# A recurrence of 256 steps with side work between them: the side work dealt out over eight steps, the cell state in PSUM

## The diff under test

It moves pieces of the side work to other steps, cuts the adjacency's way into two halves, and puts the cell state CC into PSUM bank 7, which the recurrence does not use otherwise. y is normalised in steps 4 and 5, one tile each. adjs is made in steps 5 and 6, one half each; each half has two transposes on PE (s = 6 into PB[5], s = 7 into PB[4]) and two evictions of 128 columns on ACT. The biases are added in step 2, ahead of the input products, and so open the accumulation. One of the two bn_stats moves from step 6 to step 1. The load of the next adjacency waits for the second half.

```diff
-            CC = sb("CC", [P, B, 2], where=rec)
...
+        CC = PB[7][:, 0:2 * B].rearrange("p (b k) -> p b k", k=2)
...
-                    sp.wait_ge(a_scaled, G + 1)
+                    sp.wait_ge(a_scaled, G * 2 + 2)
...
             def biases(k):
+
                 for q in range(3):
                     o = g_bank[k][:, 0:STEPS * B] if q == 2 else io_v[k][:, q, :]
-                    mm(o, brow[:, q, :], ones3[:], start=False, stop=False, skip_group_check=True)
+                    mm(o, brow[:, q, :], ones3[:], start=(q != 1), stop=False, skip_group_check=True)
+
+            def x_gate(k, q):
+                o = g_bank[k][:, 0:STEPS * B] if q == 2 else io_v[k][:, q, :]
+                mm(o, us[:, q, :], xbuf[:], start=False, stop=False, skip_group_check=True)
...
-                        if s == 7:
+                        if s == 2:
                             biases(1 - k)
-                        if s == 6:
-                            pe.wait_ge(a_scaled, G + 1)
+                        if s in (6, 7):
+                            n = s - 6
+                            pe.wait_ge(a_scaled, G * 2 + (n + 1))
                             for c in range(2):
-                                for n in range(2):
-                                    m = tr(PB[6][:, c * T + n * P:c * T + (n + 1) * P], adjs[:, n, c * P:(c + 1) * P], ident)
+                                m = tr(PB[5 - n][:, (2 + c) * P:(3 + c) * P], adjs[:, n, c * P:(c + 1) * P], ident)
                             m.then_inc(aT_ps, 1)
...
                         if s in (6, 7):
-                            c = s - 6
-                            act.wait_ge(aT_ps, G + 1)
+                            n = s - 6
+                            act.wait_ge(aT_ps, G * 2 + (n + 1))
                             av(junk[:, 0:1], ident[:, 0:1], ACT.Copy)
-                            av(adjT[:, bass.ds(G, 1), c, :].rearrange("p o n -> p (o n)"), PB[6][:, c * T:(c + 1) * T], ACT.Copy,
-                               scale=dinv[:, c:c + 1]).then_inc(adjT_ready, 1)
+                            for c in range(2):
+                                a = av(adjT[:, bass.ds(G, 1), c, n * P:(n + 1) * P].rearrange("p o n -> p (o n)"), PB[5 - n][:, (2 + c) * P:(3 + c) * P], ACT.Copy,
+                                       scale=dinv[:, c:c + 1])
+                            a.then_inc(adjT_ready, 1)
...
                     h_scaled_add(G, 1).then_inc(x2_ready, 1)
+                    v.bn_stats(st_x[:, 0, :], x_tile(2))
...
-                    y_norm(G)
+                    y_norm_tile(0)
                 if s == 5:
+                    y_norm_tile(1).then_inc(y_ready, 1)
                     dve.wait_ge(diag_ready, G + 1)
-                    for c in range(2):
-                        ins = v.tensor_scalar(adjs[:, c, :], adjn[k][:, c, :], dinv[:, c:c + 1], None, ALU.mult)
-                    ins.then_inc(a_scaled, 1)
+                if s in (5, 6):
+                    c = s - 5
+                    v.tensor_scalar(adjs[:, c, :], adjn[k][:, c, :], dinv[:, c:c + 1], None, ALU.mult).then_inc(a_scaled, 1)
                 if s == 6:
-                    for i in range(2):
-                        ins = v.bn_stats(st_x[:, i, :], x_tile(i + 2))
-                    ins.then_inc(x_stats, 1)
+                    v.bn_stats(st_x[:, 1, :], x_tile(3)).then_inc(x_stats, 1)
...
-                        v.tensor_tensor_scan(scan_flat(CC[:]), scan_flat(S[:, 0]), scan_flat(GC[:]), 0.0, ALU.mult, ALU.add).then_inc(cell_ready, 1)
+                        v.tensor_tensor_scan(scan_flat(CC), scan_flat(S[:, 0]), scan_flat(GC[:]), 0.0, ALU.mult, ALU.add).then_inc(cell_ready, 1)
```

More of the change, by code:

```diff
@@ L563, in x_transpose @@
                 m.then_inc(xT_ps, 1)
-            def x_gate(k, q):
-                o = g_bank[k][:, 0:STEPS * B] if q == 2 else io_v[k][:, q, :]
-                mm(o, us[:, q, :], xbuf[:], start=(q != 1), stop=False, skip_group_check=True)
             def biases(k):
@@ L579, in _ @@
             pe.wait_ge(xbuf_ready, 1)
+            biases(0)
             for q in (0, 1, 2):
                 x_gate(0, q)
-            biases(0)
             pe.wait_ge(state_ready, 3)
@@ L1036, in _, with y_norm_tile @@
             dve.wait_ge(xT_ps, 1)
+            def y_norm_tile(i):
+                return v.tensor_scalar(ys[:, i, :], x2s[:, i, :], mv_y[:, i, 0:1], rs_y[:, i:i + 1], ALU.subtract, ALU.mult)
             def y_norm(G):
-                for i in range(2):
-                    ins = v.tensor_scalar(ys[:, i, :], x2s[:, i, :], mv_y[:, i, 0:1], rs_y[:, i:i + 1], ALU.subtract, ALU.mult)
-                ins.then_inc(y_ready, 1)
+                y_norm_tile(0)
+                y_norm_tile(1).then_inc(y_ready, 1)
             def h_scaled_add(G, i):
```

## The program it belongs to

```python
x = x + _L0_gnn_ref(_layernorm(x), adj, ...)   # graph convolution over the first 25 nodes, 5 groups
x = x + _L0_ffn_ref(_layernorm(x), ...)        # recurrence over the 256 tokens
x = x + _L1_gnn_ref(_layernorm(x), adj, ...)   # normalised adjacency of 256 nodes, times x, times W
x = x + _L1_ffn_ref(_layernorm(x), ...)        # 8 experts, the best 2 of them for each token
```

```python
i_t = sigmoid(xi_t + h @ V_i)
g_t = tanh(xg_t + h @ V_c)
o_t = sigmoid(xo_t + h @ V_o)
c_new = h * c + i_t * g_t
h_new = o_t * tanh(c_new)
```

## Baseline

| | us |
|---|---|
| median of 3 runs | 1124.53 |
| profiled execution | 1126.91 |
| its span in the trace | 1125.1 |
| PE busy | 942.1 (84%) |
| DVE busy | 805.4 (72%) |
| ACT busy | 557.3 (50%) |
| POOL busy | 167.4 (15%) |

### One profiled run, no edit

One profiled execution on the slowest core, in us unless ns is written; L12 is line 12 of the kernel. 1 busy time (PEld: TensorE's weight loads), 2 busy tenths in 40 slices (PEclk: granted clock), 3 DMA queues, 4 the chain that ended last, 5 costly groups with the idle time before them and its releaser, 6 DMA issues.

```text
span 1125.1 us, 21842 instructions
## 1 busy us (share of the span) xinstructions
PE 942.1 (84%) x6990; PEld 643.4 (57%) x6990; DVE 805.4 (72%) x2993; ACT 557.3 (50%) x1568; POOL 167.4 (15%) x309
## 2 busy tenths in 40 slices
PE   0976777777777777777747999999999999999998
PEld 0754444444444444444425776667677766776765
DVE  4355777777777777777735778877777888777785
ACT  1233444444444444444414666666666666666664
POOL 5501111111111111111111001111010111100000
PEclk9995555555555555555557999999999999999999
DMA  7900111011111111111020000000000000000000
GB/s 203 163 3 20 39 38 37 28 34 36 37 37 33 37 37 37 32 33 33 28 70 19 1 29 29 28 28 28 0 28 28 28 28 28 28 16 12 9 9 19
DMA packets 58323, 39.70 MB, mean 35 GB/s; under 512 B 4191, under 2 KB 57636, under 8 KB 58276
## 3 DMA queue, kind: packets, MB, share of 16 engines
q1 hardware_dynamic: 55971, 36.83, 12.3%
q0 software_dynamic: 656, 2.11, 0.6%
q10 hardware_dynamic: 1674, 0.49, 0.2%
HBM read 26.12 MB, written 13.30 MB: 35 GB/s over the span
## 4 chain that ended last, share of the span: by engine, by line
PE 53%; DVE 27%; ACT 12%; issue 6%; DMA 2%; POOL 0%; SPq 0%; DVEq 0%; POOLq 0%
PE pb L680 13%; PE pb L699 12%; PE pb L594 9%; DVE CC L1111 6%; ACT tanh_c L831 5%; DVE h L1113 4%; ACT S L827 4%; DVE glo L1214 3%; PE pb L626 3%; PE pb L642 3%; PE pb L687 3%; DVE Gw L1210 2%; DVE ys L1040 2%; ACT GC L829 2%; PE pb L653 2%
## 5 line engine op out<-in xcount | busy, mean ns | idle before, releaser
L594 PEld LDWEIGHTS pb<-h,vp 128*128 128x128 bf16 x3840 | 142.2, 106 | 214.0 <-DVE h L1113 211.5
L594 PE MATMUL pb<-h,vp 128*128 128x32 f16 x3840 | 170.3, 191 | 94.0 <-DVE h L1113 86.0
L891 ACT ACTIVATE Gl<-pb,vcols 128x512 f32<-128x512 f32 x256 | 162.3, 685 | 144.8 <-PE pb L680 144.8
L1210 DVE TENSOR_TENSOR Gw<-Gl,pb 128x1024 f32<-128x1024 f32 x128 | 155.8, 1217 | 103.1 <-PE pb L687 92.6
L1214 DVE TENSOR_TENSOR glo<-Gw,ghi 128x1024 fp32r<-128x1024 f32 x128 | 157.7, 1232 | 0.0
L827 ACT ACTIVATE S<-pb 128x64 f32<-128x64 f32 x256 | 58.2, 227 | 162.4 <-PE pb L594 162.4
L871 ACT ACTIVATE ghi<-Gw 128x1024 fp32r<-128x1024 f32 x128 | 135.1, 1055 | 1.7 <-DVE Gw L1210 1.7
L568 PE MATMUL pb<-xbuf,us 128*128 128x256 f32 x198 | 118.2, 703 | 0.6 <-ACT xbuf L813 0.6
L680 PE MATMUL pb<-xhi,w1hi 128*128 128x512 f32 x256 | 115.6, 452 | 0.0
L1111 DVE TENSOR_TENSOR_SCAN CC<-S,GC 128x64 f32<-128x64 f32 x256 | 74.4, 291 | 51.7 <-ACT GC L829 46.2
L831 ACT ACTIVATE tanh_c<-CC 128x32 f32<-128x32 f32 x256 | 59.0, 231 | 93.5 <-DVE CC L1111 93.5
(11 more groups left out here) (223 smaller groups left out, 1470.1 us busy)
## 6 DMA issues: line engine op xcount, KB each, us to landing
adjn<-in_adj SPq DMA_DIRECT2D x32, 256.0 KB, 2.7
x_d<-x2s SPq DMA_DIRECT2D x33, 128.0 KB, 1.8
y_d<-ys SPq DMA_DIRECT2D x33, 128.0 KB, 1.8
yr<-y_d SPq DMA_DIRECT2D x16, 256.0 KB, 2.8
x2r<-x_d SPq DMA_DIRECT2D x16, 256.0 KB, 3.1
out<-outb SPq DMA_DIRECT2D x16, 256.0 KB, 2.3
X<-in_x SPq DMA_DIRECT2D x4, 912.0 KB, 17.5
aW<-in_L_gnn_W SPq DMA_DIRECT2D x2, 640.0 KB, 10.8
```

What stands on the lines that cost most here:

```text
L594: return mm(o, vp[p][:, q, :], h[:], start=False, stop=True, skip_group_check=True)
L891: a = av(Gl[e % 2][:, c, :], PB[2 * (e % 2) + c][:], ACT.Gelu, bias=eb1[:, e, c:c + 1])
L1210: v.tensor_tensor(Gw[e % 2][:], Gl[e % 2][:], bc(PB[5][:].unsqueeze(1), [P, 2, 4 * P]), ALU.mult).then_inc(gw_ready, 1)
```

## A guess before measuring

The prediction took a chain of waits over three engines in the recurrence as the bound, 1.83 us a floor step. Gains of 9.5 + 1.9 + 2.9 = 14.3 us off 1124.5 gave 1110.2 us, range 1105 to 1121.

## Timing with the edit

Run time went down by 0.82%.

The changed kernel took 1115.80 us, the median of 4 runs (1114.01 to 1116.96), against 1124.8 for the kernel before on the same chip: ratio 0.9918, 95% interval 0.9901 to 0.9935. The traced execution of it took 1116.04 us, that of before 1126.91. So 9.0 us went by the medians, 10.9 by the two traced executions; 14.3 were forecast. The time lies inside the stated range (1105 to 1121), but above the band that the forecast by itself was given (1107 to 1113).

What follows compares the result with a forecast made beforehand.

Steps and rivals of the forecast that it cites:

- circle of six pieces: Recurrence step: h, gate matmuls, sigmoid S with tanh GC, scan, tanh_c, next h; 1.70 us plus 0.13 of hops, floor 1.83.
- Cell state in PSUM: Recurrence: tanh_c 37 ns shorter reading CC from PSUM, scan's write costing 0; 256 x 0.037 = 9.5 us less.
- The two late steps: Steps 4 to 5 (ys) and 6 to 7 (transposes) exceed the floor by 0.06 and 0.09 us; 4.8 us over 32 groups.
- The edits costed at nothing: Biases moved to step 2 on PE and one bn_stats to step 1 on DVE: both hidden, no time gained or lost.
- A: Rival: placement buys nothing, scan pays tanh_c's 37 ns or strided reads run at half rate; 1119.7 us, chance 0.15.
- B: Rival: scan's write into PSUM costs a cycle more per element, 68 ns; 3.1 us slower, 1127.6 us, chance 0.12.
- C: Rival: shorter step uncovers PE behind step 3's input product, steps 3 to 5 keep old length; 1113.8 us, chance 0.08.
- D: Rival: more than forecast, scan up to 37 ns cheaper (1100.7 us) or clock rises to 2.4 GHz; chance 0.06.
- a sum about 1 us above before: Trainium skill's access overheads for the cell in PSUM: step 23 ns longer, 5.9 us more instead of 9.5 less.

Runs made afterwards that it cites:

- e3: Changed kernel with tanh_c also in PSUM (bank 6), written there by ACT and read there by VectorE: 1109.65 us, ratio 0.9853.
- e1: Kernel before with only the cell state CC moved to PSUM bank 7, side work left where it was: 1121.39 us, ratio 0.9956.
- e8: Changed kernel, but tanh reads 32 neighbouring elements instead of every second of 64 (other values, same work): 1117.28 us, single run.
- e2: Changed kernel with CC back in SBUF, so the side work alone: 1121.93 us, ratio 0.9963.
- e5: Changed kernel with the biases back in step 7 and both bn_stats back in step 6: 1123.12 us, ratio 0.9967.
- e9: The whole change run once more without edit, on a third chip, against the kernel before: 1114.66 us, ratio 0.9903.
- e6: Changed kernel with the adjacency whole again (both adjs in step 5, four transposes in step 6), y still split: 1128.13 us, ratio 1.0010.
- e4: Changed kernel with GC also in PSUM (bank 6), h*c written there, and an added ACT wait for that product: 1116.58 us, ratio 0.9913.
- e7: Kernel of e3, but tanh_c in PSUM written and read at every second element: 1110.31 us, ratio 0.9850.

## Review

### Why the prediction was right, and where it was off

**What bounds the kernel.** Right. The circle of six pieces was the bound before and is after; only what is in it, or stands ahead of something in it, moved the time. One piece holds more than was read from it: the 0.63 of the gates covers a wait for h2, so hs and h2 on DVE lie in the circle too. In before the ninth matmul with h starts 485 ns behind the start of h, and the tenth, the first with h2, 577 behind it, where the others lie some 27 apart (medians). The forecast did not need this; e3 gained by it.

**Cell state in PSUM: the term that was mis-sized.** Forecast 37 ns a step and 9.5 us, measured 24 ns and 256 x 0.024 = 6.2 us (e1: 5.7 in the recurrence). Two parts. tanh_c fell by 33 ns, not 37: GC, from which the 37 was read, is no full stand-in. The stride is not the reason (e8); that GC runs right behind S may be, a doubt that the prediction named and went past. And the scan rose by 8 to 9 ns where 0 was taken: the row that it was taken from, lg against wrb, was a read out of PSUM, while the scan's new access is a write. The reads behaved as that row said (h * c 185 to 180, h 191 to 188 in e3); a read row does not price a write. Both were inside the bounds that the prediction gave.

**The two late steps.** Right, in place and in size: 4 to 5 from 1.894 to 1.808, 6 to 7 from 1.916 to 1.812; above the floor step of 1.834 that is 0.06 + 0.08, 32 x 0.14 = 4.5 us of the 4.8 forecast, and e2 measured 4.1. The details held: transposes 1.19 behind the h of step 5 (1.21 said), two of them 0.69 (0.66), S 0.90 behind its h, and no wait of PE for the second half in step 7 (gates over at 309.38, transposes from 309.39). The two adjT were a little dearer than the 0.25 each that I expected, 0.62 for both, and fitted.

**The edits costed at nothing.** Right as long as all are made. The prediction asked of each whether it is hidden where it goes; it didn't ask what it would cost to leave it where it was. For the biases that is 0.22 us a group (e5), so their move is a condition of the halves; that the change made it was luck as far as the prediction goes. The cover of bn_stats in step 1 had "nothing to spare", and the trace of after shows it end where the scan starts (300.66), 1.25 behind h, with no loss.

**The sum against the median.** 14.3 forecast less 11.15 measured in the recurrence leaves 3.15, and the rest of the distance from 1110.2 to 1115.8 is 2.4 us of the comparison: the 14.3 was taken off the median of three runs, 1124.5, while the traced execution from which the terms came stood at 1126.91, and the 9, 15 and 7 runs of before on the three chips of the experiments had medians of 1126.42, 1126.87 and 1126.41. 1126.91 - 11.15 = 1115.8. That this meets the median to the tenth is chance. Why the four runs of before next to those of the change (1124.8) lie some 2 us below those on the other chips, no run shows, and with it stays open why the medians there lie 9.0 apart and in e9 11.75.

**The rivals.** A and B hang on the scan's group: 328 for A, 359 for B, 299 measured. B is out; of A a quarter happened (9 of 37 ns). C did not come: the input product of step 3 ends at 303.18, the next gates start at 303.28, 0.10 of room where 0.08 was said. Of D neither half came: the scan isn't cheaper, and the clock stayed at 0.50. The Trainium skill's Perfetto Trace Analysis, section Optimizing Scalar/DVE Operations, on which a sum about 1 us above before was set beside the forecast, has ScalarE some 42 ns cheaper on PSUM, and the trace agrees in sign with 33; it has VectorE some 65 dearer, and the trace shows 8 to 9 dearer for the scan's write and 3 to 5 cheaper for reads. The Trainium skill gives them there as engine-busy times and not as what a row of the profile lasts; so read, ScalarE agrees closely, since what stands right behind tanh_c on ACT starts 42 ns sooner (last section). VectorE doesn't: what follows h * c on DVE starts 97 ns behind it in after instead of 102.

### What to carry to other kernels

Where a chain of small instructions over several engines sets the time, the memory that a tile lies in is a term of the chain: try what ACT reads or writes there in PSUM (it gained where ACT started from idle; the one write behind another instruction gained nothing), and price each access from a row of the same direction, reads from reads and writes from writes. Side work costs nothing only while, on each engine, it ends before that engine's next link; deal it out by that rule, all pieces together, since one piece left behind can eat the gain of the others (e5, e6). And set a predicted difference against one measured the same way: terms read from a trace against two traces, link by link, before the medians are asked.

### What the runs showed of the hardware that was not expected

ACT gains on both sides of a small instruction of 128x32: reading PSUM instead of SBUF 33 ns (231 to 198), writing it 16 more (198 to 182), in both cases on an engine that was idle before. Writing gained nothing for GC, which runs behind another ACTIVATE (193 to 197); that its place is the reason is not shown. The Trainium skill's ScalarE: Activation LUTs, section Step-by-step: what each stage is for, calls PSUM the destination of lower latency for ScalarE, without a figure; e3 agrees with 16 ns, and e4 shows a case in which it does not help.

VectorE hardly minds: 8 to 9 ns more for the scan's write of 64 elements, 9 for the write of h * c in e4 (180 to 189), 3 to 5 less for reads. The writes don't look like a cost per element, since 64 and 32 elements paid the same. A stride of two in PSUM costs ACT nothing here, in (e8, 198 both ways) or out (e7, 182 both ways).

The rows of the work on ACT right behind the shortened tanh got longer, by 8 to 13 ns with the same shapes: the eviction xbuf went from 366 to 379 ns, the sums of rows (junk) from 400 to 408. This comes with the cell in PSUM: e1 has 379 and 408, e2 364 and 399. It is no loss, as the time lines of before and of after show for tanh_c and xbuf:

```profile
306.08 0.23 ACT L831 ACTIVATE tanh_c<-CC 128x32 f32<-128x32 f32 x1 [0.36 <-DVE CC L1111]
306.21 0.37 ACT L813 ACTIVATE xbuf<-pb 128x256 f32<-128x256 f32 x1
```

```profile
301.00 0.20 ACT L832 ACTIVATE tanh_c<-pb 128x32 f32<-128x32 f32 x1 [0.37 <-DVE pb L1116]
301.09 0.38 ACT L814 ACTIVATE xbuf<-pb 128x256 f32<-128x256 f32 x1
```

The next instruction starts before tanh_c ends, and by the medians of all groups xbuf starts 94 ns behind the start of tanh_c instead of 136 and ends 472 behind it instead of 503. So a read out of PSUM gives ACT back 42 ns earlier, more than the 33 by which the row of tanh_c fell. A write into PSUM doesn't: in e3, where tanh_c is 16 ns shorter, xbuf again starts 94 behind it. There only the result is ready sooner.
